# Down products of two mixture-of-experts stages: three products of halves, or one plain float32 product

## What was changed

The hidden tile is copied once, by ScalarE, into a plain float32 tile `hT`; VectorE's `hl` is dropped. The down product is one plain float32 matmul for each 128x128 block, with `W2` as loaded. The weights' splits (8 of stage A, 4 of stage B) fall away and `W2` is loaded straight into place. `y_ps` holds 128 columns a tile in place of 256, and VectorE alone copies it into `yo`.

```diff
-            def low_a(n):
-                eng.wait_ge(a_hh, n + 1)
-                if n >= 2:
-                    eng.wait_ge(a_down, n - 1)
-                v.tensor_tensor(hl[:, n % 2, :], hid_ps[2 + n % 2][:], hh[:, n % 2, :].bitcast(F32),
-                                ALU.subtract).then_inc(a_hl, 1)
...
-                v.tensor_tensor(dst, dst, yv[:, 0:odd + 1, 0, :], ALU.add).then_inc(done, 1)
+                v.tensor_copy(yo[:, q % 2, (j - odd) * P:(j + 1) * P], y_ps[pair % 2][:, 0:(odd + 1) * P]).then_inc(done, 1)
...
-                a.activation(hh[:, n % 2, :], hid_ps[2 + n % 2][:], ACT.Copy).then_inc(a_hh, 1)
+                a.activation(hT[:, n % 2, :], hid_ps[2 + n % 2][:], ACT.Copy).then_inc(a_hh, 1)
...
-                a.activation(dst, yv[:, 0:odd + 1, 1, :], ACT.Copy).then_inc(copied, 1)
...
             def down_a(n):
...
-                eng.wait_ge(a_hl, n + 1)
+                eng.wait_ge(a_hh, n + 1)
...
-                    t.matmul(y[:, c0:c0 + 2 * P], hh[:, n % 2, cs], w2a[:, bass.ds(e * (2 * FA) + c * 2 * P, 2 * P)],
-                             start=c == 0, stop=False)
-                    t.matmul(y[:, c0:c0 + P], hl[:, n % 2, cs], w2a[:, bass.ds(e * (2 * FA) + c * 2 * P, P)],
-                             start=False, stop=False)
+                    t.matmul(y[:, c0:c0 + P], hT[:, n % 2, cs], w2a[:, bass.ds(e * FA + c * P, P)], start=c == 0, stop=False)
...
             def turn_b(m):
                 eng.wait_ge(b_hb, m + 1)
                 if m:
-                    eng.wait_ge(b_hl, m)
+                    eng.wait_ge(b_hh, m)
...
             def down_b(m):
...
-                    t.matmul(y[:, c0:c0 + 2 * P], hh[:, m % 2, es], w2b[:, bass.ds(g * (2 * BT) + e * 2 * P, 2 * P)],
-                             start=e == 0, stop=False)
-                    ins = t.matmul(y[:, c0:c0 + P], hl[:, m % 2, es], w2b[:, bass.ds(g * (2 * BT) + e * 2 * P, P)],
-                                   start=False, stop=e == EG - 1)
+                    ins = t.matmul(y[:, c0:c0 + P], hT[:, m % 2, es], w2b[:, bass.ds(g * BT + e * P, P)],
+                                   start=e == 0, stop=e == EG - 1)
```

More of the change, by code:

```diff
@@ L76, in build @@
         X = sb("X", [P, NB * BT])
+        with nc.sbuf_tensor("plain", [P, 4 * EA * FA], F32) as plain:
+            pass
         region1 = sb("region1", [P, 4 * EA * FA], F32R)
@@ L87, in build @@
         sg = sb("sg", [P, 2, BT])
-        hh = sb("hh", [P, 2, BT], F32R)
+        hT = sb("hT", [P, 2, BT])
         hl = sb("hl", [P, 2, BT], F32R)
@@ L138, in build @@
         w1h, w1l = part(region1, 0, AW), part(region1, 1, AW)
-        w2a = part(region1, 1, 2 * AW)
+        w2a = plain[:, 2 * AW:3 * AW]
         bw1h, bw1l, bw3h, bw3l = (part(region2, k, BW) for k in range(4))
-        w2b = part(region2, 2, 2 * BW)
+        w2b = staged[:, 4 * BW:5 * BW]
         KDS, KPS, QPS, QDS = 3, 3, 4, 3
@@ L208, in build @@
         biased = sem("biased")
+        in_w2a, in_w2b = sem("in_w2a"), sem("in_w2b")
         logits_a, exp_in, exp_done = sem("logits_a"), sem("exp_in"), sem("exp_done")
@@ L223, in build @@
         s_xT, s_xh, s_xl = sem("s_xT"), sem("s_xh"), sem("s_xl")
-        a_up, a_relu, a_hT, a_hh, a_hl, a_down, a_y = (sem(n) for n in (
-            "a_up", "a_relu", "a_hT", "a_hh", "a_hl", "a_down", "a_y"))
-        a_yc, b_yc = sem("a_yc"), sem("b_yc")
+        a_up, a_relu, a_hT, a_hh, a_down, a_y = (sem(n) for n in (
+            "a_up", "a_relu", "a_hT", "a_hh", "a_down", "a_y"))
         a_sum = sem("a_sum")
-        b_z1, b_up, b_sg, b_sw, b_hb, b_hT, b_hh, b_hl, b_down, b_y = (sem(n) for n in (
-            "b_z1", "b_up", "b_sg", "b_sw", "b_hb", "b_hT", "b_hh", "b_hl", "b_down", "b_y"))
+        b_z1, b_up, b_sg, b_sw, b_hb, b_hT, b_hh, b_down, b_y = (sem(n) for n in (
+            "b_z1", "b_up", "b_sg", "b_sw", "b_hb", "b_hT", "b_hh", "b_down", "b_y"))
         r_xn, r_fwd, r_xTf, r_logits, r_scores, r_sgm = (sem(n) for n in (
@@ L319, in build @@
             raw_src.append((a_w1[:, e * FA:(e + 1) * FA], w1h[:, e * FA:(e + 1) * FA], w1l[:, e * FA:(e + 1) * FA]))
-        for e in range(EA):
-            v = w2a[:, e * 2 * FA:(e + 1) * 2 * FA].rearrange("p (c s d) -> p c s d", c=CA, s=2)
-            raw_src.append((a_w2[:, e * FA:(e + 1) * FA], v[:, :, 0, :], v[:, :, 1, :]))
         NRAW_A = len(raw_src)
         EQ = BT // P
-        for q in range(EB // EQ):
-            v = w2b[:, q * 2 * BT:(q + 1) * 2 * BT].rearrange("p (c s d) -> p c s d", c=EQ, s=2)
-            raw_src.append((b_w2[:, q * BT:(q + 1) * BT], v[:, :, 0, :], v[:, :, 1, :]))
         for src, wh, wl in ((b_w1, bw1h, bw1l), (b_w3, bw3h, bw3l)):
@@ L331, in build @@
         NRAW_B = len(raw_src)
-        FOLD = range(NRAW_A + EB // EQ, NRAW_B)
+        FOLD = range(NRAW_A, NRAW_B)
         raw_src.append((c_w, flat(wch), flat(wcl)))
@@ L365, in split_step @@
         def split_step(k):
-            return 4 * (k - NRAW_A) + 3
+            return 4 * (k - NRAW_A) + 19
         def tiles_of(q):
@@ L385, in build @@
         iotan, rowid = iot[:, 0:GA * NT], iot[:, GA * NT:]
-        SPLIT_P, SPLIT_V = 4, NRAW_A - 4
+        SPLIT_P = 4
         ctx2 = yg[:].rearrange("p r k v -> p (r k v)")
@@ L410, in fill_a @@
                 sp.dma_start(rows.rearrange("(p j) d -> p j d", p=P), src).then_inc(filled_a, 16)
-            for k in range(NRAW_A // 2):
+            for k in range(NRAW_A):
                 load_raw(k)
-            sp.dma_start(staged[P - 1:P, NRAW_A * BT:], a_b1).then_inc(in_last, 16)
+            sp.dma_start(staged[P - 1:P, NRAW_A * BT:(NRAW_A + EA) * BT], a_b1).then_inc(in_last, 16)
             sp.wait_ge(bias_row, 1)
             sp.dma_start(brow.rearrange("k (p j) -> p k j", p=P), bias16).then_inc(bias_row, 16)
-            for k in range(NRAW_A // 2, NRAW_A):
-                load_raw(k)
+            for e in range(0, EA, 2):
+                sp.dma_start(w2a[:, e * FA:(e + 2) * FA], a_w2[:, e * FA:(e + 2) * FA]).then_inc(in_w2a, 16)
             for b in range(BH, NB):
@@ L503, in _ @@
             load_raw(NRAW_A + 1)
+            sp.dma_start(w2b, b_w2).then_inc(in_w2b, 16)
             sp.wait_ge(logits_a, NH2)
@@ L1019, in _ @@
             v.tensor_copy(pick[:], spread(pickcol[:], [1, 3], [0, P])).then_inc(consts, 1)
-            for k in range(SPLIT_P, 12):
+            for k in range(SPLIT_P, NRAW_A):
                 split_low(k)
@@ L1139, in x_low, with rows_out @@
                     eng.wait_ge(w_sel, weights_done(q))
-            def low_a(n):
-                eng.wait_ge(a_hh, n + 1)
-                if n >= 2:
-                    eng.wait_ge(a_down, n - 1)
-                v.tensor_tensor(hl[:, n % 2, :], hid_ps[2 + n % 2][:], hh[:, n % 2, :].bitcast(F32),
-                                ALU.subtract).then_inc(a_hl, 1)
-            def rows_out(q, j, pair, copied, count, done):
-                eng.wait_ge(copied, count)
+            def rows_out(q, j, pair, down, count, done):
+                eng.wait_ge(down, count)
+                if j < 2 and q >= 2:
+                    eng.wait_ge(y_st[q % 2], 16 * (q // 2))
                 odd = j % 2
-                yv = y_ps[pair % 2][:].rearrange("p (t s d) -> p t s d", t=2, s=2)
-                dst = yo[:, q % 2, (j - odd) * P:(j + 1) * P].rearrange("p (t d) -> p t d", t=odd + 1)
-                v.tensor_tensor(dst, dst, yv[:, 0:odd + 1, 0, :], ALU.add).then_inc(done, 1)
+                v.tensor_copy(yo[:, q % 2, (j - odd) * P:(j + 1) * P], y_ps[pair % 2][:, 0:(odd + 1) * P]).then_inc(done, 1)
             def background(h, T):
@@ L1193, in _ @@
             x_low_first(0, 1)
-            for k in range(12, NRAW_A):
-                split_low(k)
             x_low_first(0, 2)
-            low_a(0)
             for n in range(NA):
@@ L1200, in _ @@
                 q, j = group_a(n)
[L1201 to L1207, removed]
+                if ends_pair(n, SA):
+                    rows_out(q, j, pair_of(group_a, n)[0], a_down, n + 1, a_y)
                 if j == 0 and q + 1 < QA:
@@ L1273, in gate_b @@
                 ins.then_inc(b_hb, 1)
[L1275 to L1279, removed]
             def out_b(m):
@@ L1283, in out_b @@
                 if ends_pair(m, SB):
-                    rows_out(QA + q, j, pair_of(group_b, m)[0], b_yc, pair_of(group_b, m)[0] + 1, b_y)
+                    rows_out(QA + q, j, pair_of(group_b, m)[0], b_down, m + 1, b_y)
             eng.wait_ge(a_down, NA)
@@ L1298, in _ @@
                     x_low_first(QA + h * GB, 2)
-                low_b(m)
                 if m:
@@ L1543, in _ @@
                 unfold(k)
-            for k in range(EA, NRAW_A):
-                split_high(k)
             def x_high_first(q, k):
@@ L1570, in relu, with copy_a @@
                 a.activation(zb[:, n % 2, :], hid_ps[n % 2][:], ACT.Relu).then_inc(a_relu, 1)
-            def high_a(n):
+            def copy_a(n):
                 eng.wait_ge(a_hT, n + 1)
@@ L1620, in _ @@
```

(49 more changed lines are left out.)

## The computation

```python
# stage A: top 2 of 8 experts, hidden width 512
h = jax.nn.relu(jnp.einsum('bsd,edf->bsef', x, W1) + b1)
y = jnp.einsum('bsef,efd->bsed', h, W2) + b2
out = jnp.einsum('bsed,bse->bsd', y, combine)
# stage B: top 4 of 16 experts, hidden width 128
h = jax.nn.silu(x2 @ W1[e].T + b1[e]) * (x2 @ W3[e].T + b3[e])
y = y + (h @ W2[e].T + b2[e]) * we[:, None]
```

## The kernel as it stood

| what | value |
| --- | --- |
| time, median of 3 runs (lowest to highest) | 847.46 us (846.71 to 848.67) |
| the profiled execution: its time, its span | 846.87 us, 845.1 us |
| granted TensorE clock, mean | 0.962 |
| busy: TensorE, VectorE, ScalarE, GpSimd | 748.2, 635.2, 502.7, 398.5 us |
| TensorE busy in 50 to 160 us (stage A) | 103.57 of 110 us |
| TensorE busy in 160 to 276 us (stage A) | 103.51 of 116 us |
| TensorE busy in 276 to 390 us (stage B) | 95.57 of 114 us |
| TensorE busy in 390 to 510 us (stage B) | 110.88 of 120 us |

### Its profile

The page is one execution under the profiler, slowest core; times in us unless marked ns, Lnnn a source line. Parts: engine busy times, 40 slices in busy tenths (PEclk is TensorE's granted clock), DMA queues, the critical chain, the costliest instruction groups (busy, mean ns, idle before and its releaser), DMA issues.

```text
span 845.1 us, 17576 instructions
## 1 busy us (share of the span) xinstructions
PE 748.2 (89%) x5374; PEld 573.1 (68%) x5374; DVE 635.2 (75%) x1875; ACT 502.7 (59%) x990; POOL 398.5 (47%) x462
## 2 busy tenths in 40 slices
PE   6589999998988796988799999789999999997997
PEld 5477887887877685877688888545555555554775
DVE  5969765575588586769867786687888888894896
ACT  2745665555744565775566776354555555555796
POOL 5446776177002777510277760356775344555000
PEclk9689999999989998899999999899999999998899
DMA  9395688772113229111225220244555454441011
GB/s 310 109 309 185 217 290 258 256 229 84 44 44 97 70 74 363 48 31 40 74 67 156 82 66 19 75 113 121 149 136 140 122 167 126 122 122 28 12 38 50
DMA packets 96496, 106.55 MB, mean 126 GB/s; under 512 B 12724, under 2 KB 70468, under 8 KB 95127
## 3 DMA queue, kind: packets, MB, share of 16 engines
q1 hardware_dynamic: 76856, 78.04, 29.3%
q0 software_dynamic: 8608, 18.22, 8.2%
q10 hardware_dynamic: 10944, 9.18, 3.9%
HBM read 69.21 MB, written 36.18 MB: 125 GB/s over the span
## 4 chain that ended last, share of the span: by engine, by line
PE 50%; DVE 19%; POOL 11%; issue 8%; DMA 5%; ACT 4%; SPq 2%; DVEq 0%; POOLq 0%; ACTq 0%
POOL yg L657 5%; PE y_ps L1936 4%; PE y_ps L2165 3%; PE y_ps L2066 3%; PE hid_ps L2051 2%; PE hid_ps L2141 2%; PE hid_ps L2153 2%; PE hid_ps L2142 2%; PE tr_ps L2221 2%; PE hid_ps L1924 2%; POOL xr L648 2%; PE hid_ps L2035 2%; DVE negmax L1333 2%; POOL rstd L789 1%; PE y_ps L297 1%
## 5 line engine op out<-in xcount | busy, mean ns | idle before, releaser
L648 POOL DMA_INDIRECT xr<-b_tokens,idx_sb x70 | 67.1, 959 | 117.2 <-DVE idx_sb L909 95.8
L1936 PE MATMUL y_ps<-region,hh 128*128 x312 | 84.4, 348 | 10.2 <-DVE hl L1145 9.7
L1333 DVE TENSOR_REDUCE negmax<-hid_ps 128x4 f32<-128x512 f32 x128 | 85.6, 684 | 6.3 <-PE hid_ps L2142 5.9
L1145 DVE TENSOR_TENSOR hl<-hid_ps,hh 128x512 fp32r<-128x512 f32 x78 | 53.8, 690 | 46.5 <-ACT hh L1576 43.1
L657 POOL DMA_INDIRECT yg<-a_rows,idx_a x64 | 62.0, 970 | 41.0 <-issue 41.0
L679 POOL DMA_INDIRECT yg<-b_rows,idx_b x64 | 61.8, 965 | 37.9 <-issue 36.3
L2142 PE MATMUL hid_ps<-region 128*128 128x512 f32 x128 | 76.1, 596 | 0.0
L2066 PE MATMUL y_ps<-region,hh 128*128 x280 | 75.5, 346 | 0.1
L1570 ACT ACTIVATE zb<-hid_ps 128x512 f32<-128x512 f32 x78 | 46.4, 595 | 45.6 <-PE hid_ps L1916 44.0
L1668 ACT ACTIVATE sg<-hid_ps 128x512 f32<-128x512 f32 x70 | 41.8, 597 | 49.3 <-PE hid_ps L2037 47.5
L1936 PEld LDWEIGHTS y_ps<-region,hh 128*128 128x128 f32 x312 | 59.7, 191 | 16.6 <-issue 16.4
(11 more groups left out here) (359 smaller groups left out, 2303.4 us busy)
## 6 DMA issues: line engine op xcount, KB each, us to landing
region<-k_strips SPq DMA_DIRECT2D x128, 64.0 KB
region<-k_strips SPq DMA_DIRECT2D x32, 256.0 KB, 3.0
region<-hl SPq DMA_DIRECT2D x128, 64.0 KB
k_strips<-k_halves SPq DMA_DIRECT2D x24, 256.0 KB
region<-nought SPq DMA_DIRECT2D x6, 1024.0 KB, 13.8
a_rows<-yo SPq DMA_DIRECT2D x20, 256.0 KB, 3.5
b_rows<-yo SPq DMA_DIRECT2D x18, 256.0 KB, 2.1
staged<-a_w_in SPq DMA_DIRECT2D x16, 256.0 KB, 6.1
```

The costliest lines, as they stand in the source:

```text
L648: g.indirect_dma_start(xr[:, q % 3, j * RB:j * RB + w], None, src, bass.IndirectOffsetOnAxis(ap=rows.bitcast(U32), axis=0)).then_inc(x_til ...
L1333: v.tensor_reduce(negmax[:, s % 2, b, :], hid_ps[b % 2][:].rearrange("p (i k) -> p i k", i=HG), AX, ALU.max, negate=True).then_inc(c_max, 1)
L1936: t.matmul(y[:, c0:c0 + 2 * P], hh[:, n % 2, cs], w2a[:, bass.ds(e * (2 * FA) + c * 2 * P, 2 * P)], start=c == 0, stop=False)
```

## Expected

The prediction took TensorE as the engine nearest its limit in both expert stages, most often stopped by waits for `hl`. Its terms, 27 + 4 + 5 - 9 = 27 us off 847.5 us, gave 820 us, range 804 to 837 us.

## Measured

The edit saved 3.6% of the run time.

The kernel after takes 817.45 us, median of 9 runs (815.70 to 819.88); the kernel before took 848.07 us in the runs beside it (10 runs, 843.92 to 852.53). The ratio is 0.964, with a 95% interval of 0.9615 to 0.9666: 30.6 us less. The profiled execution took 822.74 us, the longest of its kernel; its span is 819.8 us. So the two profiles show 25.3 us of the gain. Some of the 30.6 us may go with TensorE's granted clock: one execution of each kernel had a mean of 0.962, and their spans are 845.1 and 818.1 us, 27.0 us apart, while most executions of the kernel after had 0.967 to 0.972.

A forecast was written before the change was run, and what follows sets the result against it.

The forecast's parts named there:

- removing `hl` would bring most of the gain: Both expert stages: the wait that most often stops TensorE, for VectorE's `hl`, goes; 27 us on the path to the end.
- 27 us of named waits would come back: TensorE's waits for `hl`, 9.7 us before stage A's down products and 17.4 us before stage B's transposes, are removed: 27 us.
- 5 us from VectorE's lost work and the weights' splits: VectorE loses 102 us of work, so routing and next tiles' splits come earlier; with the weights' splits at the start, 5 us.
- 4 us from products that are 0.03 us cheaper a tile: Down products: eight plain passes take 0.89 us a tile against 0.92 us for four high-low pairs; 4 us over 148 tiles.
- 9 us of new waits, on gathers: Gathers and their DMA do not get shorter, so TensorE catches up with some of them: 9 us lost.
- The way to the other side, plain passes that do not overlap, 1.01 us a tile: Down products: passes fail to overlap at seams, costing 13 us, while gathers hold stage ends: 861 us; chance of slower 0.05.

## Looking back

### Why the prediction came out in time, and where its steps did not

The main cause of the 30.6 us is what VectorE lost: the subtraction `hl`, which makes the low half of each hidden tile, and its place in VectorE's fixed order. It took 148 times 0.69 us, 102 us (VectorE's busy time in the two expert stages fell by 91 us, as records overlap). In these stages VectorE also splits the gathered rows, does the routing and, in stage B, the last step of the activation, `zb`. With the subtraction put back into the new kernel at its old place, behind ScalarE's copy of the tile, and no tile waiting for it, the time rose from 0.964 to 0.9871 of the time before, 19.6 us. With `hl` left out of the old kernel, its products unchanged, 845.94 us became 823.94 us. In stage B the put-back work is what counts, as VectorE waited for only 0.5 us before it; in stage A VectorE also waited for 49.9 us before it, mostly for ScalarE's copy, and which of the two counts there stays open.

That removing `hl` would bring most of the gain was right. That the time, 817.45 us, lies so near the 820 us forecast is luck in part: the sum had terms of the wrong size that cancelled.

- *27 us of named waits would come back.* TensorE's waits for `hl` (9.7 us in stage A, 17.4 us in stage B) are gone, but they were not all `hl`'s own. TensorE's idle time in the two stages fell by 15.7 us only. In stage B 10.5 us of wait stand before the transposes again, now for `zb`. A wait bears the name of the last thing to come out of VectorE's queue. The page before had a row that hints at it: the weight loads of the same transposes wait for `zb`.

```profile
L2051 PEld LDWEIGHTS hid_ps<-ident,zb 128*128 128x128 f32 x280 | 34.6, 144 | 30.7 <-DVE zb L1271 22.2
```

  The longest wait shows it in full. VectorE's timeline before (start us, us, line, output and inputs, and in brackets its own idle time):

```profile
325.18 0.68 DVE L1279 TENSOR_TENSOR hl<-hid_ps,hh 128x512 fp32r<-128x512 f32 x1
331.11 2.32 DVE L1031 SCALAR_TENSOR_TENSOR X<-yg,gates,X 128x128 f32<-128x128 f32 x8 [5.25 <-DMA yg<-a_rows,idx_a]
333.46 0.42 DVE L1268 TENSOR_TENSOR zb<-hid_ps,sg 128x256 f32<-128x256 f32 x1
333.80 0.60 DVE L1271 SCALAR_TENSOR_TENSOR zb<-hid_ps,w,sg 128x128 f32<-128x128 f32 x2
334.32 0.68 DVE L1279 TENSOR_TENSOR hl<-hid_ps,hh 128x512 fp32r<-128x512 f32 x1
```

  and the same place after, with TensorE:

```profile
316.18 0.39 PE L1990 MATMUL hid_ps<-region,xTh 128*128 x1
...
318.21 2.32 DVE L1028 SCALAR_TENSOR_TENSOR X<-yg,gates,X 128x128 f32<-128x128 f32 x8 [6.69 <-DMA yg<-a_rows,idx_a]
...
320.57 0.43 DVE L1250 TENSOR_TENSOR zb<-hid_ps,sg 128x256 f32<-128x256 f32 x1
320.91 0.60 DVE L1253 SCALAR_TENSOR_TENSOR zb<-hid_ps,w,sg 128x128 f32<-128x128 f32 x2
...
321.57 1.12 PE L1998 MATMUL hid_ps<-ident,zb 128*128 128x128 f32 x4 [5.00 <-DVE zb L1253]
```

  Before, TensorE waited 4.81 us at 335.14 us "for `hl`", after, 5.00 us at 321.57 us "for `zb`". In both VectorE itself stood still for gathered rows on their way by DMA (5.25 and 6.69 us), then did the weighted sum of those rows, and only then the tile's `zb`, though after the change TensorE's up product had ended at 316.57 us. Before, `zb` was done at 334.40 us and `hl` at 335.00 us, so `hl` itself held TensorE for 0.60 us of the 4.81. If that holds for all 12 of these waits, at most 7 us of the 17.4 were `hl`'s own, an estimate that leaves about the 10.5 us measured. The Trainium skill, "TensorE: Matmul & The Clock Gate", section "Architectural detail: the array is 16× 32×32, not 1× 128×128", says that VectorE and ScalarE take their instructions strictly first in, first out. The order of VectorE's rows agrees: `zb` stands behind the sum that waited for the gathered rows.
- *5 us from VectorE's lost work and the weights' splits.* The mechanism was right and the size far too small. The subtraction put back without a tile waiting for it costs 19.6 us: what follows in VectorE's order comes later. In stage B TensorE then waits 15.6 us for `zb` in place of 10.5, in stage A 4.5 us in place of 2.1 for `xTl`, the low half of gathered rows. This is not a term beside the 27 us but the larger part of the same gain; TensorE's own wait for `hl` adds about 4 us at a like granted clock. The weights' splits, dropped at the start, moved the first down product from 50.5 to 50.6 us, that is nowhere.
- *4 us from products that are 0.03 us cheaper a tile.* 0 us. The passes are 0.11 us apart as forecast, no further than with 16 columns. But a tile of stage A that waits for nothing took 2.12 us with the halves (the old kernel without `hl`) and 2.13 to 2.14 us with plain products.
- *9 us of new waits, on gathers.* Of the 10.5 us that bear the name of VectorE's `zb`, the longest wait, 5.00 us, stands behind a gather, but it was there before as 4.81 us. In stage A TensorE's wait behind GpSimd's gathers grew from 2.9 to 5.1 us. So the two waits that stand behind gathers grew by 2.4 us and not by 9. The gathers moved with the stages: the one above landed 13 us earlier, as stage A ended 13 us earlier.
- *The way to the other side, plain passes that do not overlap, 1.01 us a tile.* It did not come: the next product started 0.89 us after the first pass.

What stays open: about 8 us (0.9738 less 0.964, times 848; the intervals allow 2 to 14) by which the new kernel is faster than the old one without `hl`. The rest of the change is worth about as much with `hl` in both kernels: the new one with `hl` back and waited for took 0.9922 of the old one's time, 6.6 us less. Part of the 8 us may go with the granted clock, which was 0.961 to 0.966 in the executions of the old kernel without `hl` and 0.962 to 0.972 in those of the new one. Where they come closest, the spans are 823.7 and 818.1 us (both 0.962), and 820.4 and 818.8 against 817.7 us (0.966 and 0.967): 1 to 6 us. Why the clocks differ isn't shown. The traces show no part of the 8 us in the two stages (460.8 and 460.2 us), 1.3 us in the time of the first down product (50.6 and 51.9 us) and 3.2 us in the last stages, whose code is the same (308.4 and 311.6 us). The row copies that ScalarE no longer makes and the dropped splits were not run by themselves.

### What to carry to other kernels

A wait is named after the last result of a queue, so removing that result gives back its own time and leaves the rest under another name; ask what the awaited engine was doing before it. Work taken off an engine that also feeds the bottleneck in a fixed order can be worth more than the wait that bears its name: put the work back without that wait, and run it, to see which of the two counts (here 19.6 us without the wait, some 4 us more with it). Work that is put back at its old place also brings back what its own engine waits for there; to price the work alone, move it or drop that wait. And compare executions at a like granted clock before reading a difference of a few us. A full second engine (here VectorE, busy in 72% of the two stages, 349.6 of 483.9 us) is a reason to look there before counting TensorE's cycles.

### What was not expected of the hardware

At 128 columns a plain float32 product costs TensorE no more than two float32r matmuls, 0.22 us (two passes 0.11 us apart) against 0.23 us for a pair with 256 and 128 columns. At 512 columns it is another matter. TensorE's timeline of the kernel before, with the two passes of one plain product, and two float32r matmuls:

```profile
145.48 1.10 PE L2010 MATMUL cb_ps<-yg,sg 128*128 128x512 f32 x2 [1.82 <-DVE sg L1228]
...
254.63 0.39 PE L1915 MATMUL hid_ps<-region,xTl 128*128 x1
...
254.86 0.39 PE L1916 MATMUL hid_ps<-region,xTh 128*128 x1
```

The two passes take 1.10 us together and one of them 0.62 us (the median of its records), so they start 0.48 us apart, twice the 0.23 us between float32r matmuls of 512 columns (254.63 to 254.86). Two such passes, 0.96 us, are about four times a float32r matmul. The Trainium skill, "FP8 and Floating Point Precision", section "TensorE Precision Notes", gives true FP32 four passes through the array. The 512 columns agree with it. At 128 columns the passes are 0.11 us apart, about a quarter of 0.48 us; there it is the float32r matmuls that gain little from their fewer columns, as a pair of 256 and 128 columns takes 0.23 us, like a single one of 512.
